# A decoder of six layers on one core: autocorrelation products on one engine, bias and routing work of GpSimd placed elsewhere

### Which function is being tuned?

```python
Q, K, V = (linear(t, W, b).reshape(B, L, 16, 8) for ...)      # query from x, key and value from ctx
corr = irfft(rfft(Q) * conj(rfft(K))).mean(axis=-1)           # one curve of 128 lags per head
top_w, top_idx = top_k(corr, 4); top_w = softmax(top_w)
out = sum(top_w[i] * roll(V, top_idx[i]) for i in range(4))   # a convolution of V with four spikes
out = linear(out, Wo, bo)
...
probs = softmax(x @ Wr + br); gates, ids = top_k(probs, 2)
# per expert: the cap tokens of largest gate are kept
y = sum over experts of gate * (silu(x @ W1[e] + b1[e]) @ W2[e] + b2[e])
```

### What was edited?

The `v_sin` products move from GpSimd to VectorE, between its own products and additions. The output bias is added by GpSimd in four instructions of one group each: two ahead of the front part's loop, two at the ends of its first two steps; VectorE waits for a count of 4 instead of 16. The four `kind` instructions wait for the third comparison of rounds 0, 1, 2 and 3 instead of for the gates.

```diff
--- before.py
+++ after.py
@@ -1231,11 +1231,13 @@
                 dve.bn_stats(core.stats[:, b, :], core.x[:, b, :]).then_inc(au_stat, 1)
 
         dve.wait_ge(k_spec_copied, 2)
-        dve.wait_ge(biased, B)
+        dve.wait_ge(biased, groups)
         by_head(dve, y_cos, v_cos, 0, 0, y_cos_done)
+        by_head(dve, y_sin, v_sin, 1, 0, y_sin_done)
         for g in range(1, groups):
             by_head(dve, y_cos, v_cos, 0, g, y_cos_done)
             convolve(g - 1)
+            by_head(dve, y_sin, v_sin, 1, g, y_sin_done)
         convolve(groups - 1)
         for g in range(groups):
             au_finish(g)
@@ -1249,6 +1251,15 @@
         au.make_constants(pool)
         inverse_deviation(core, pool, EARLY, au_early, au_early_rstd)
         inverse_deviation(core, pool, LATE, au_var, au_rstd)
+
+        def add_bias(g):
+            seqs = slice(Q * g, Q * g + Q)
+            pool.wait_ge(au_normed, Q * (g + 1))
+            pool.tensor_tensor(core.x[:, seqs, :], core.x[:, seqs, :], over(out_bias[:, :], Q), ALU.add)\
+                .then_inc(biased, 1)
+
+        add_bias(0)
+        add_bias(1)
         for g in range(groups):
             par = g % 2
             pool.wait_ge(spectra, 5 * g + 2)
@@ -1260,12 +1271,8 @@
             pool.wait_ge(even_done, g + 1)
             pool.tensor_tensor(even[:, par, :, :], even[:, par, :, :], odd[:, par, :, :], ALU.subtract)\
                 .then_inc(diff_done, 1)
-        pool.wait_ge(au_normed, B)
-        with pool.Fori(0, B) as b:
-            pool.tensor_tensor(core.x[:, b, :], core.x[:, b, :], out_bias[:, :], ALU.add).then_inc(biased, 1)
-        pool.wait_ge(k_spec_copied, 2)
-        for g in range(groups):
-            by_head(pool, y_sin, v_sin, 1, g, y_sin_done)
+            if g + 2 < groups:
+                add_bias(g + 2)
         pool.wait_ge(conv_done, groups)
         then.pool_first(pool)
         for g in range(groups):
@@ -1768,12 +1775,15 @@
         pool.memset(y[:, :, SHARED, :], 0.0).then_inc(made, 1)
         pool.wait_ge(m.loaded, 16 * 13)
 
-        pool.wait_ge(levelled, 1)
+        pool.wait_ge(*reached_done(3))
         pool.tensor_tensor(kind[0][:, :], flat(pick[0]), kinds[:, 128:256], ALU.mult).then_inc(kind_step.sem, 1)
+        pool.wait_ge(*reached_done(6))
         pool.tensor_tensor(kind[1][:, :], flat(pick[1]), kinds[:, 256:384], ALU.mult).then_inc(kind_step.sem, 1)
         pool.wait_ge(*kind_step(1))
+        pool.wait_ge(*reached_done(9))
         pool.tensor_tensor(kind[0][:, :], kind[0][:, :], kinds[:, 0:128], ALU.add).then_inc(kind_step.sem, 1)
         pool.wait_ge(*kind_step(3))
+        pool.wait_ge(*reached_done(12))
         pool.tensor_tensor(kind[0][:, :], kind[0][:, :], kind[1][:, :], ALU.add).then_inc(kind_done.sem, 1)
         pool.wait_ge(*t_out(32))
         pool.wait_ge(*cleared(16))
```

### What did one profiled run look like?

How to read it: one execution, slowest core, us unless ns; L and a number is a source line. 1 busy time by engine, 2 the same in 40 slices (tenths; PEclk the granted TensorE clock), 3 DMA queues, 4 the chain that set the end, 5 groups by cost and what they waited for, 6 DMA issues and landing times.

```text
span 559.9 us, 13243 instructions
## 1 busy us (share of the span) xinstructions
PE 461.7 (82%) x5196; PEld 371.3 (66%) x5196; DVE 346.3 (62%) x974; ACT 246.3 (44%) x530; POOL 211.1 (38%) x246
## 2 busy tenths in 40 slices
PE   2788999999999998999999999998367242699960
PEld 1566877777777676899889988887167231476630
DVE  5555767777777644666666676534696878644113
ACT  4755666666655435555555553222131100245520
POOL 3544768679942432300000010211662100747630
PEclk9898999999999999999999999999576555599985
DMA  7971042210000200400000000000023200134406
GB/s 225 395 300 59 3 152 77 78 41 4 2 3 2 85 2 1 91 0 0 0 0 0 0 0 1 20 20 1 0 107 119 82 1 0 40 106 124 124 28 225
DMA packets 26793, 35.25 MB, mean 63 GB/s; under 512 B 5292, under 2 KB 18808, under 8 KB 26488
## 3 DMA queue, kind: packets, MB, share of 16 engines
q1 hardware_dynamic: 23720, 30.28, 16.4%
q0 software_dynamic: 1280, 2.71, 1.8%
q10 hardware_dynamic: 1744, 1.58, 0.8%
HBM read 28.97 MB, written 5.58 MB: 62 GB/s over the span
## 4 chain that ended last, share of the span: by engine, by line
PE 70%; DVE 18%; issue 4%; DMA 3%; ACT 3%; POOL 2%; SPq 0%; POOLq 0%; DVEq 0%; ACTq 0%
PE bank L1362 8%; PE bank L717 5%; PE bank L1416 5%; PE bank L697 5%; PE bank L1917 5%; DVE at_nmax L546 4%; PE bank L691 4%; PE bank L678 4%; PE bank L1909 3%; PE bank L1486 3%; PE bank L1404 3%; PE bank L1430 3%; PE bank L772 3%; PE bank L1393 2%; PE bank L760 2%
## 5 line engine op out<-in xcount | busy, mean ns | idle before, releaser
L546 DVE TENSOR_REDUCE at_nmax<-bank 128x4 bf16<-128x512 f32 x128 | 82.4, 685 | 46.9 <-PE bank L678 46.9
L467 ACT ACTIVATE at_p<-bank 128x512 f32<-128x512 f32 x128 | 69.2, 596 | 39.0 <-PE bank L697 39.0
L104 POOL TENSOR_TENSOR var<-var,eps 128x4 f32<-128x4 f32 (+1 forms) x10 | 2.2, 222 | 144.3 <-DVE var L97 144.3
L691 PE MATMUL bank<-ident_b,at_nmax 128*128 128x128 bf16 x512 | 43.4, 223 | 4.4 <-DVE at_nmax L546 3.6
L691 PEld LDWEIGHTS bank<-ident_b,at_nmax 128*128 128x128 bf16 x512 | 31.3, 99 | 19.0 <-issue 9.6
L1754 POOL DMA_INDIRECT mo_rows<-mo_table,mo_src_row x20 | 23.2, 1159 | 44.0 <-DVE mo_dst_row L2080 39.1
L717 PE MATMUL bank<-at_p,at_v 128*32 128x128 f32 x1024 | 35.0, 276 | 3.7 <-issue 3.3
L1917 PE MATMUL bank<-mo_w,mo_h 128*128 128x128 f32 (+1 forms) x192 | 34.4, 302 | 0.3
L1917 PEld LDWEIGHTS bank<-mo_w,mo_h 128*128 128x128 f32 (+1 forms) x192 | 24.3, 178 | 12.5 <-issue 8.1
L717 PEld LDWEIGHTS bank<-at_p,at_v 128*32 128x32 f32 x1024 | 26.2, 109 | 8.0 <-issue 3.5
L1416 PE MATMUL bank<-li_v,li_am 128*128 128x65 f32 x256 | 30.4, 272 | 0.4 <-issue 0.4
(11 more groups left out here) (281 smaller groups left out, 1211.2 us busy)
## 6 DMA issues: line engine op xcount, KB each, us to landing
fo_w<-in_up_stages SPq DMA_DIRECT2D x9, 512.0 KB, 9.1
fo_w<-in_down_stages SPq DMA_DIRECT2D x9, 512.0 KB, 4.4
at_k_ctx<-in_ctx_heads SPq DMA_DIRECT2D x1, 4096.0 KB, 21.5
mo_w<-in_L_ffn_W SPq DMA_DIRECT2D x16, 256.0 KB, 3.1
mo_planes<-mo_zeros SPq DMA_DIRECT2D x1, 2048.0 KB, 7.5
mo_table<-mo_n SPq DMA_DIRECT2D x1, 1088.0 KB, 4.0
x<-in_x SPq DMA_DIRECT2D x4, 256.0 KB, 3.7
au_ctx<-in_ctx SPq DMA_DIRECT2D x4, 256.0 KB, 3.4
```

The source lines that it names most:

```text
L467: act.activation(m.p[:, s % 2, J * g:J * g + J, :], bank_t[g][:, :].rearrange("p (j t) -> p j t", j=J), ACT.Exp, scale=scale).then_inc(exp ...
L546: dve.tensor_reduce(m.nmax[:, J * g:J * g + J], bank_s[g % 2][:, :].rearrange("p (j t) -> p j t", j=J), AX.X, ALU.max, negate=True).then_i ...
L691: pe.matmul(bank_t[g][:, j * T:(j + 1) * T], m.nmax[:, h:h + 1].to_broadcast([T, T]), core.ident_b[:, :], start=(j == 0), stop=False, skip ...
```

### How fast was the old version?

| | us |
|---|---|
| median of 3 runs (lowest, highest) | 558.74 (555.74, 560.44) |
| profiled execution | 561.69 |
| its span, first to last instruction | 559.9 |
| TensorE busy in the span | 461.7 |
| VectorE busy | 346.3 |
| ScalarE busy | 246.3 |
| GpSimd busy | 211.1 |

### Faster or slower?

New time over old: 0.9946, so faster.

The changed kernel takes 553.21 us (median of 19 runs, 551.33 to 560.08), the kernel before 556.49 us (19 runs, 554.10 to 562.23). The ratio is 0.9946, 95% interval [0.9922, 0.997]. A second comparison gave 0.9966 [0.9941, 0.9991]. It is faster by a few tenths of a per cent, within the 1% that was called no change.

The account below looks back on a forecast made before the run. The prediction took the chain as 70% TensorE, with GpSimd lengthening VectorE's instructions in the top-k stage, convolution and search. 0.95 + 1.02 + 0.67 = 2.64 us off the median 558.74 gave 556.1 us; range 553.0 to 559.6.

Parts of the forecast that it names:

- Picks: Top-k stage: without GpSimd's bias additions beside them, VectorE's eight picks take 2.15 us instead of 3.10, saving 0.95 us.
- The cast beside them: Top-k stage, ahead of the picks: the cast may shorten too, but ScalarE raises the weights beside it; nothing counted.
- Front part: Four GpSimd bias additions of 128x512, taken as 1.26 us each (other end 1.65), with nobody waiting: cost 0.
- Products: Convolution: VectorE's twelve instructions reach the first finish in 7.32 us instead of 8.34, saving 1.02 us.
- 0.72 us after it: Convolution: the last addition, reading its predecessor's result, starts 0.72 us after its product; the other steps are 0.60 us.
- Kinds: Search: with the kinds moved between comparisons, round 0 takes 2.49 us like round 1 instead of 3.16, saving 0.67 us.
- The cover by TensorE's counting: Search: VectorE's 0.38 us wait for TensorE hides 0.26 us of copy delay; without it four rounds pay 1.0 us.
- the slow one: Convolution rival: long products belong to the place, not GpSimd; 7.8 us slower, 566.5 us; chance 3%.
- The late kinds: Search rival: GpSimd wakes too late in the gap, kinds still meet comparisons; 0.67 us come back, 556.8 us; chance 8%.
- the other cause: Rival: slow picks and slow round 0 have another cause, such as the table's store; gain 1.02 us, 557.7; chance 6%.
- TensorE did not take over: Convolution rival: TensorE, perhaps at its lower clock, becomes the limit; 1.1 us lost, 557.2 us; chance 8%.
- The fifth rival: TensorE stays at its higher clock into the router: 2.7 us more gained, 553.4 us; chance 4%.

Follow-up runs that it names:

- bias alone: Kernel before with only the bias additions moved ahead: first pick to the addition behind the picks 2.18 us instead of 3.14.
- products alone: Kernel before with only the products moved to VectorE: first product to first finish 7.42 us instead of 8.34; total 558.18 us beside 556.65 of the kernel before.
- additions beside: Changed kernel plus four useless 128x512 GpSimd additions of two SBUF tiles during the products: first product to first finish 11.70 us instead of 7.43.
- kinds alone: Kernel before with only the kinds moved to the ends of search rounds 0 to 3: round 0 takes 2.49 us instead of 3.16.
- first-spectrum version: Changed kernel with VectorE's first two products waiting only for the first copied spectrum: first addition of picks to first finish 11.82 us instead of 12.33.
- shared products: Changed kernel with GpSimd again multiplying one spectrum, VectorE the other from PSUM into a PSUM bank: ratio to the kernel before 0.996 [0.9935, 0.9986].

### Why was the prediction right?

The forecast was 2.64 us off the kernel before; the stretches gave 2.54, the medians 3.28, the ratio 3.0 (0.9946 of 556.49). 556.1 us stood on a median of three runs at 558.74; over 19 runs that median is 556.49, so the level was 2.25 too high, not the step. 553.21 lies only 0.21 us inside the range for that reason; that it lies inside is in part luck, and the three stretches, not the total, bear the mechanism out.

- Picks: 0.95 forecast, 0.97 measured, and the bias alone gives 0.96. The cast beside them fell from 0.42 to 0.17 us and moved nothing, as said. That the sum needed no term for L1203 is luck: it took 0.17 us beside the additions in the profile that the prediction read and 0.52 in two others (products alone), 0.35 us that the change saves besides whenever it falls so.
- Front part: cost 0, measured 0.01 us; the new GpSimd shape takes 1.26 to 1.28 us, the end of the bounds that was taken.
- Products: 1.02 forecast, 0.91 measured. The 0.60 held; the mis-sized term is the last step, "0.72 us after it": the last addition starts 0.80 us behind its product (405.26 to 406.06). Both its inputs come from SBUF, where the row behind the 0.72 had one from PSUM; whether that is the cause no run separated.
- Kinds: 0.67 forecast, 0.66 measured. The cover by TensorE's counting was not needed, and the kind does not meet the copy as the prediction had it: the copy has ended when the kind starts.
- Rivals: the slow one (the place, not GpSimd) falls by the products alone, and the additions beside show GpSimd bringing the price back. The late kinds fall by the profile after, the other cause by bias alone and kinds alone. TensorE did not take over in this change, but it was only 0.78 us away: it took over in the first-spectrum version and with the shared products, by the clock that this rival named. The fifth rival didn't come by itself; its price of 2.7 us, made to happen, was 2.22.

### What carries over to other kernels?

Look beside each long VectorE instruction for a GpSimd one that reads SBUF at the same time: half the products given to GpSimd cost VectorE more than doing them all, and with one of VectorE's inputs in PSUM the two engines worked side by side (0.6 to 0.7 us for a VectorE instruction, 4.17 us for GpSimd's four products instead of 6.01). Work that nobody waits for belongs beside instructions that it was seen not to slow, here a head sum of 0.67 us, or where the other engine waits. And before shortening a chain, see at which clock the engine behind it will start: two versions with a shorter chain on VectorE gave most of that gain back there.

### What did the runs show of the hardware that was not expected?

TensorE begins the convolution at granted 0.50, the level of 1.2 GHz, after a wait in these four kernels, and is at the upper level at different times: from about 405.1 in the changed kernel (begun at 401.80) and from about 413.2 in the kernel before (begun at 409.90), but only from about 410.5 with the shared products (begun at 404.31) and from about 409.1 in the first-spectrum version (begun at 403.37). In three of the thirteen profiles the clock also fell for some 3 us inside the front part, whose length was 37.87 us there instead of 36.21, with the same code. What decides either was not settled.
